# Earlier weight loads and a new order of steps in a two-block vision tower on eight cores

### Which function is being tuned?

```python
h = tokens(x) @ W.T                                  # patches of 768 pixels
h = h + attn0(layernorm(h))                          # fast-weight attention, keys and values of image 0
h = h + gelu(layernorm(h) @ in_w.T + in_b) @ out_w   # width 768
h = h + mixer(layernorm(h))                          # selective scan, 384 channels x 16 states:
#   state = exp(A * dt) * state + dt * B * u ; y = sum_n C_n * state_n ; gated, projected back
h = h + ffn(layernorm(h))                            # scale = 1 / mean(|w|): weights rounded to -1, 0, 1
```

### What does the change do?

The loads for the mixer and for the quantised network are issued behind the load of the second pair of patches, ahead of the third and fourth pair; before, they stood behind the fourth. Eleven small loads (convolution, biases, decay rates) move from SyncE's queue to ScalarE's, ahead of its first step, behind a wait for the first three loads. The first `rows` load waits for three more setup steps. All lists in `AT` are made anew. In the new order the two `qsum` steps stand at 97 and 131 (before: 111 and 117), the last step of the last scan unit at 1970 (before: 1888), and the last step of all at 2112 in both.

```diff
@@ AT: of 42 lists, all made anew, four are shown @@
-    quant=[166, 182, 225, 229, 111, 117, 147, 151, 153, 154, 155, 160, 162, 172, 175, 179],
+    quant=[28, 46, 173, 218, 97, 131, 181, 185, 186, 187, 188, 189, 209, 210, 252, 255],
-    mixer0=[245, 247, 248, 252, 246, 250, 251, 258, 249, 255, 257, 261, 264, 267, 268, 269, 273, 271, 285, 272, 286],
+    mixer0=[229, 234, 238, 241, 230, 236, 239, 242, 231, 237, 240, 243, 244, 245, 283, 263, 266, 389, 417, 533, 551],
-    rows0=[275, 276, 277, 278, 279, 280, 281, 282],
+    rows0=[294, 304, 314, 335, 360, 382, 404, 438],
-    back13=[1920, 2015, 2022, 2028, 2031, 2033, 2039, 2038, 2043, 2047, 2052, 2059, 2061, 2064, 2069, 2072, 2074, 2076, 2082, 2086, 2089, 2091, 2095, 2094, 2098, 2101, 2102, 2103, 2105, 2106, 2108, 2110, 2111, 2112],
+    back13=[2002, 2016, 2017, 2019, 2020, 2023, 2025, 2035, 2028, 2029, 2037, 2038, 2040, 2046, 2050, 2060, 2062, 2066, 2067, 2069, 2080, 2083, 2085, 2082, 2086, 2090, 2091, 2092, 2100, 2102, 2108, 2109, 2111, 2112],
...
@@ -449,11 +449,7 @@
                         load(begun[1], [(wk, w_key), (wg, w_gate), (wv, w_value), (dec, dec_c.partition_broadcast(128)), (wq, w_query), (wo, w_outt)])
                     if (g, p) == (0, 1):
                         load(begun[2], [(wfi[0:DH], ffn_in[0:DH]), (wfi[DH:DH + 1], ffn_in[DH:DH + 1]), (wfo[:], ffn_out)])
-                    elif (g, p) == (0, 3):
-                        load(begun[3], [(winp[:], w_inp), (cw[:], conv_w), (wxp[:, :, 0:R], w_xp[:, :, 0:R]), (wxp[:, :, BROW:PROWS], w_xp[:, :, R:]), (wdt[0:R, :], w_dt)])
-                        load(begun[3], [(wdt[R:R + 1, c * 128:(c + 1) * 128], b_dt[:, c:c + 1].rearrange("p c -> c p")) for c in range(IC)], allow_slow_non_contiguous=True)
-                        load(begun[3], [(cvec[:, i, :], v) for i, v in ((0, conv_b), (2, d_skip), (3, alpha), (4, fgate))])
-                        load(rates_loaded, [(rlog, a_log), (rpick, pick_c[R:R + N, 0]), (rgath, gather_c)])
+                        load(begun[3], [(winp[:], w_inp), (wxp[:, :, 0:R], w_xp[:, :, 0:R]), (wxp[:, :, BROW:PROWS], w_xp[:, :, R:]), (wdt[0:R, :], w_dt)])
                         load(begun[4], [(qraw, q_in), (qraw2, q_out), (identb[:], identb_c), (gin[:], g_in.partition_broadcast(TT)), (gout[:], g_out.partition_broadcast(TT)),
                                         (wop[:], w_op)])
                 elif name == "save":
@@ -468,6 +464,9 @@
                         sp.wait_ge(*done("save", s))
                         if s == 0:
                             sp.wait_ge(*done("qw", 1, 2))
+                            sp.wait_ge(*done("m", J - 2))
+                            sp.wait_ge(*done("arow", J * NR - 1))
+                            sp.wait_ge(*done("brow", J * NR - 1))
                     if s:
                         sp.wait_ge(*done("cmul" if which else "dbu", last_unit(s - 1, IC - 1) - N + ROWS * (q + 1)))
                     sp.dma_start(bc[:, which, ROWS * q:ROWS * (q + 1), 0:width(s)],
@@ -741,6 +740,13 @@
         def _(act):
             for dst, src in ((mask[:], mask_c), (decp[:], decp_c)):
                 act.dma_start(dst, src).then_inc(begun[2], 16)
+            act.wait_ge(begun[0], W_X0)
+            for dst, src in ((cw[:], conv_w), *((cvec[:, i, :], v) for i, v in ((0, conv_b), (2, d_skip), (3, alpha), (4, fgate)))):
+                act.dma_start(dst, src).then_inc(begun[3], 16)
+            for c in range(IC):
+                act.dma_start(wdt[R:R + 1, c * 128:(c + 1) * 128], b_dt[:, c:c + 1].rearrange("p c -> c p"), allow_slow_non_contiguous=True).then_inc(begun[3], 16)
+            for dst, src in ((rlog, a_log), (rpick, pick_c[R:R + N, 0]), (rgath, gather_c)):
+                act.dma_start(dst, src).then_inc(rates_loaded, 16)
             for name, *key in order:
                 if name == "x0turn":
                     act.wait_ge(*done("x0tr"))
```

More of the change, by code:

```diff
@@ L161 @@
 AT = dict(
-    setup=[0, 1, 9, 11, 12, 13, 14, 17, 18, 20, 23, 22, 28, 30, 33, 35, 32, 36, 27, 40, 34, 38, 39, 37, 42, 59, 61, 41, 44, 62, 65, 43, 46, 64, 67, 45, 48, 66, 69, 47, 50, 68, 71, 49, 52, 70, 73, 51, 54, 72, 75, 53, 56, 74, 77, 55, 58, 78, 82, 87, 81, 85, 89, 93, 101, 84, 88, 92, 86, 91, 96, 100, 104, 90, 95, 98, 103, 106, 108, 112, 115, 105, 109, 113, 107, 116, 118, 121, 124, 110, 119, 120, 123, 126, 128, 133, 137, 125, 129, 131, 127, 132, 134, 136, 139, 231, 240, 242, 233, 241, 244],
@@ L163 @@
-    quant=[166, 182, 225, 229, 111, 117, 147, 151, 153, 154, 155, 160, 162, 172, 175, 179],
-    front00=[8, 10, 15, 19, 21, 24, 25, 26, 29, 60, 63, 114, 122, 140, 143, 144, 145, 146, 150, 156, 159, 163, 168, 176, 188, 184, 191, 190, 194, 197, 201, 203, 206, 207, 209, 211, 212, 216, 219],
-    back00=[1245, 1250, 1268, 1284, 1288, 1292, 1311, 1329, 1336, 1389, 1445, 1459, 1466, 1474, 1492, 1542, 1550, 1557, 1561, 1569, 1578, 1594, 1607, 1812, 1600, 1651, 1800, 1803, 1807, 1875, 1818, 1878, 1881, 1882, 1884, 1891, 1896, 1900, 1903, 1912, 1917],
@@ L178 @@
-    front13=[365, 974, 1018, 1032, 1057, 1060, 1063, 1080, 1091, 1093, 1097, 1101, 1112, 1115, 1119, 1123, 1124, 1133, 1136, 1142, 1183, 1186, 1195, 1202, 1200, 1207, 1211, 1220, 1229, 1252, 1255, 1267, 1274, 1279, 1286, 1318, 1322],
-    back13=[1920, 2015, 2022, 2028, 2031, 2033, 2039, 2038, 2043, 2047, 2052, 2059, 2061, 2064, 2069, 2072, 2074, 2076, 2082, 2086, 2089, 2091, 2095, 2094, 2098, 2101, 2102, 2103, 2105, 2106, 2108, 2110, 2111, 2112],
-    mixer0=[245, 247, 248, 252, 246, 250, 251, 258, 249, 255, 257, 261, 264, 267, 268, 269, 273, 271, 285, 272, 286],
@@ L181 @@
-    rows0=[275, 276, 277, 278, 279, 280, 281, 282],
-    gate0=[253, 256, 254, 260, 259, 263],
-    scan00=[291, 289, 2, 290, 310, 312, 315, 321, 330, 287, 3, 295, 311, 314, 322, 326, 337, 288, 4, 297, 317, 323, 328, 331, 341, 5, 316, 318, 327, 333, 339, 344, 6, 325, 345, 350, 354, 362, 368, 7, 329, 348, 353, 361, 367, 372, 335, 358, 360, 369, 371, 377, 355, 359, 366, 373, 376, 378, 363, 379, 384, 386, 394, 411, 370, 382, 385, 395, 399, 416, 374, 389, 393, 400, 407, 419, 387, 391, 397, 404, 413, 423, 392, 418, 429, 432, 436, 450, 401, 422, 434, 438, 440, 459, 405, 424, 437, 444, 446, 465, 433, 426, 442, 448, 453, 466, 470, 472],
@@ L184 @@
-    scan01=[431, 439, 447, 454, 456, 458, 473, 445, 451, 455, 461, 463, 478, 449, 460, 467, 474, 480, 482, 457, 471, 479, 483, 485, 491, 462, 476, 481, 487, 490, 494, 477, 486, 492, 495, 497, 503, 484, 489, 493, 499, 501, 505, 488, 498, 504, 507, 509, 510, 496, 502, 511, 516, 518, 525, 500, 514, 519, 526, 528, 535, 508, 522, 524, 537, 540, 552, 517, 523, 530, 538, 546, 556, 527, 531, 536, 544, 548, 561, 532, 533, 547, 550, 555, 564, 534, 543, 553, 559, 562, 569, 545, 549, 563, 566, 568, 576, 588, 603],
@@ L185 @@
-    scan02=[558, 551, 565, 574, 578, 580, 597, 560, 570, 577, 583, 585, 600, 567, 571, 582, 589, 595, 604, 579, 573, 587, 591, 599, 611, 584, 592, 598, 605, 613, 615, 594, 596, 610, 616, 620, 623, 601, 602, 614, 627, 633, 638, 607, 608, 619, 629, 637, 642, 617, 625, 645, 650, 653, 657, 624, 628, 648, 658, 661, 679, 631, 632, 651, 662, 667, 688, 652, 636, 660, 669, 672, 703, 663, 654, 668, 681, 683, 706, 666, 675, 680, 687, 690, 711, 670, 677, 686, 710, 714, 739, 689, 692, 702, 712, 719, 742, 750, 753],
@@ L186 @@
-    mixer1=[435, 443, 464, 468, 441, 452, 506, 512, 469, 475, 515, 521, 542, 554, 557, 581, 586, 593, 590, 609, 618, 621, 736, 746],
-    rows1=[575, 606, 612, 641, 643, 678, 695, 723],
-    gate1=[630, 635, 664, 673, 747, 812],
-    scan10=[696, 698, 713, 716, 705, 722, 726, 765, 699, 715, 725, 707, 728, 733, 774, 709, 729, 727, 718, 731, 738, 776, 732, 730, 720, 737, 741, 781, 748, 734, 743, 752, 758, 783, 749, 751, 756, 764, 767, 786, 771, 757, 769, 773, 775, 809, 778, 760, 777, 780, 784, 814, 787, 772, 782, 792, 795, 816, 789, 791, 785, 797, 803, 820, 790, 796, 788, 800, 806, 829, 801, 798, 794, 805, 808, 833, 819, 802, 815, 826, 832, 842, 822, 807, 818, 831, 837, 844, 823, 810, 824, 834, 841, 848, 828, 838, 840, 849, 854, 863, 870, 1290, 1302],
@@ L190 @@
-    scan11=[843, 835, 850, 845, 853, 861, 883, 855, 851, 846, 858, 869, 886, 857, 856, 864, 872, 876, 891, 859, 860, 866, 873, 879, 896, 862, 868, 878, 882, 888, 899, 871, 874, 880, 885, 893, 904, 889, 881, 890, 897, 903, 910, 895, 887, 894, 900, 908, 913, 898, 892, 906, 912, 917, 922, 901, 902, 909, 915, 921, 925, 905, 907, 919, 924, 929, 934, 911, 916, 923, 927, 933, 937, 914, 920, 931, 936, 941, 944, 918, 928, 935, 942, 947, 950, 926, 932, 939, 948, 953, 956, 930, 940, 945, 954, 959, 963, 987, 1294, 1306],
@@ L191 @@
```

(55 more changed lines are left out.)

12 lines of the change are left out of this document (removed).

### What did one profiled run look like?

The page is one execution under the profiler, slowest core; times in us unless marked ns, Lnnn a source line. Parts: engine busy times, 40 slices in busy tenths (PEclk is TensorE's granted clock), DMA queues, the critical chain, the costliest instruction groups (busy, mean ns, idle before and its releaser), DMA issues. The chain is left out here.

```text
span 566.7 us, 6815 instructions; the slowest of 8 cores (558.0 to 566.7 us)
## 1 busy us (share of the span) xinstructions
PE 450.0 (79%) x1941; PEld 306.3 (54%) x1941; DVE 428.0 (76%) x843; ACT 359.1 (63%) x732; POOL 288.6 (51%) x449
## 2 busy tenths in 40 slices
PE   2996399999897789989769899889768776783474
PEld 2985298958663545765346555555224432452243
DVE  0333163354989999879999699989898999977884
ACT  0232214368877778999686799768977953552452
POOL 0100022101656466755636275956577676777883
PEclk9998599999999799999979979959797985596555
DMA  8806303006930017400003940000451000000001
GB/s 201 244 0 128 91 1 98 0 1 176 281 142 1 1 52 194 138 10 1 1 0 92 242 191 1 1 2 4 149 170 70 2 0 0 2 13 12 18 6 39
DMA packets 18120, 39.30 MB, mean 69 GB/s; under 512 B 3633, under 2 KB 13521, under 8 KB 17986
## 3 DMA queue, kind: packets, MB, share of 16 engines
q1 hardware_dynamic: 17826, 38.76, 23.5%
q10 hardware_dynamic: 256, 0.10, 0.1%
HBM read 37.45 MB, written 1.40 MB: 69 GB/s over the span
## 5 line engine op out<-in xcount | busy, mean ns | idle before, releaser
L1233 POOL TENSOR_TENSOR ssm_mem<-ssm_mem 128x448 f32<-128x448 f32 (+1 forms) x192 | 179.4, 952 | 101.7 <-DVE ssm_mem L1096 51.7
L688 PE MATMUL bank<-ssm_mem,ident 128*128 128x448 f32 (+1 forms) x384 | 173.7, 577 | 34.8 <-POOL ssm_mem L1233 30.6
L1096 DVE TENSOR_TENSOR_SCAN ssm_mem<-bank,ssm_mem 128x452 f32<-128x452 f32 (+1 forms) x192 | 179.0, 967 | 7.1 <-ACT bank L865 4.5
L688 PEld LDWEIGHTS bank<-ssm_mem,ident 128*128 128x128 f32 x384 | 74.1, 213 | 110.7 <-POOL ssm_mem L1233 74.7
L865 ACT ACTIVATE bank<-ssm_mem,amat 128x448 f32<-128x448 f32 (+1 forms) x192 | 109.4, 581 | 15.4 <-DVE ssm_mem L1096 12.6
L1084 DVE TENSOR_TENSOR ssm_mem<-bank,ssm_mem 128x448 f32<-128x448 f32 (+1 forms) x192 | 99.8, 553 | 9.4 <-PE bank L688 8.9
L865 ACT ACT_TABLE_LOAD x38 | 48.8, 1283 | 1.0 <-DVE bank L1073 0.3
L1196 POOL TENSOR_TENSOR small<-small,nhalf 112x2 f32<-112x2 f32 (+1 forms) x24 | 17.9, 746 | 51.8 <-DVE small L1016 51.7
L661 PE MATMUL bank<-xT,winp 96*128 96x448 f32 (+1 forms) x96 | 38.3, 534 | 5.3 <-ACT xT L799 3.0
L1211 POOL TENSOR_TENSOR h<-h,xln 112x384 f32<-112x384 f32 (+1 forms) x8 | 7.2, 895 | 64.4 <-DVE xln L1042 64.4
L805 ACT ACTIVATE xln<-h,small 112x192 f32<-112x192 f32 x42 | 21.0, 540 | 27.3 <-POOL small L1197 27.0
(11 more groups left out here) (151 smaller groups left out, 703.4 us busy)
## 6 DMA issues: line engine op xcount, KB each, us to landing
ssm_mem<-rows_scratch SPq DMA_DIRECT2D x16, 896.0 KB, 18.4
ssm_mem<-rows_scratch SPq DMA_DIRECT2D x16, 672.0 KB, 4.4
front_mem<-in_xt SPq DMA_DIRECT2D x6, 672.0 KB, 8.1
out_tiles<-h SPq DMA_DIRECT2D x6, 168.0 KB, 2.1
ssm_mem<-in_q_in SPq DMA_DIRECT2D x1, 768.0 KB, 7.4
front_mem<-in_xt SPq DMA_DIRECT2D x2, 336.0 KB, 7.1
ssm_mem<-in_x0t SPq DMA_DIRECT2D x1, 588.0 KB, 6.6
wtok<-in_w_tok SPq DMA_DIRECT2D x1, 576.0 KB, 7.3
```

Source lines behind the costliest of these rows:

```text
L688: pe.matmul(images(bank[:, YBANK, :], s), ident[:], carried(st[:, i % STBUF, :], s)[:, :, 1:], start=n == 0, stop=n == N - 1).then_inc(sem ...
L1096: dve.tensor_tensor_scan(st[:, i % STBUF, 0:n], bank[:, i % RATES, 0:n], st[:, i % STBUF, 0:n], 0.0, ALU.mult, ALU.add).then_inc(sems[name ...
L1233: pool.tensor_tensor(part, part, images(bc[:, 1, n, :], s), ALU.mult).then_inc(sems[name], 1)
```

### What were the times without the change?

| what | before |
|---|---|
| time, median of 3 runs | 565.32 us (563.87 to 582.07) |
| the profiled execution: its own time, span of its slowest core (6) | 568.63 us, 566.7 us |
| spans of the eight cores | 558.0 to 566.7 us |
| busy: PE, DVE, ACT, POOL | 450.0 (79%), 428.0 (76%), 359.1 (63%), 288.6 (51%) us |
| DMA in the first two of 40 slices (14.2 us each) | 201 and 244 GB/s |
| DMA in slices three and four | 0 and 128 GB/s |
| sizes of all loads up to the last quantised one, in the new order of issue, with the first two pairs of patches | 8.2 MB |
| first and last start of a scan (DVE, L1096) | 139.8 and 495.8 us |
| scan, one of 192 (DVE, L1096) | 967 ns |

### Did it help?

The kernel now needs 5.0% less time.

The changed kernel takes 535.59 us (median of 4 runs, 534.92 to 537.0) against 564.6 us for the kernel before on the same chip: a ratio of 0.950, interval 0.946 to 0.954. One of the four runs of the kernel before, 582.07 us, was in a slower state and is left out of the ratio. The prediction was 546 us, in a range of 532 to 558.

What follows compares the result with a forecast made beforehand. TensorE was taken to set the pace up to the first scan at 139.8 us, VectorE after it. 565.3 - 15.2 (TensorE idle) - 1.5 (slow matmuls) - 3 (tail) = 545.6; predicted 546 us, range 532 to 558.

Steps and rivals of the forecast that it cites:

- The tail: Behind the last scan: back work moves into the scan stage's 24.6 us of idle VectorE, counted as 3 us saved.
- The hole in the front: Before the first scan: loads issued at about 20 us end ScalarE's wait for quantised weights, removing 15.2 us of TensorE idle time.
- 1.5 us of slow matmuls: Right behind the front's hole: about 1.5 us saved on TensorE matmuls that ran at the low clock.
- shift the end nearly one to one: From the first scan on VectorE sets the pace, so moving the scans' start moves the kernel's end nearly as much.
- the term of 16.7 us: Front, before the first scan: 15.2 us of TensorE idle time and 1.5 us of low-clock matmuls removed.
- The small loads: ScalarE's queue, around 14 to 20 us: issuing them costs some 6 us while ScalarE is idle, so nothing or 1 us.
- The risk to the other side: Scan stage: steps ahead of unready scan steps double idle VectorE from 24.6 to some 50 us, about 571 us; slower 0.05.

### Why was the prediction right in sum and wrong in its parts?

**The main cause.** The gain comes from the new order of steps. The order alone, with the old loads and two small setup steps (`ratepick` and `ratediag`, which prepare the decay rates) put back to a late place, took 536.94 us (ratio 0.948); the whole change took 535.59 us (0.950). The new order puts back work into gaps that VectorE had during the scans. VectorE's idle time between the first and the last scan fell from 24.6 to 5.9 us (medians of the eight cores), the stretch kept its length (351.6 and 352.6 us), and the tail behind the last scan fell from 70.8 to 44.5 us. The rows of VectorE's output step, one for each of the fourteen token tiles, show what moved. They are from the tail of core 4, first before, then after (columns: shapes, count, busy us, mean ns, idle before us and releaser):

```profile
L1166 DVE SCALAR_TENSOR_TENSOR h<-bank,small_b,h 112x192 f32<-112x192 f32 x14 | 5.2, 408 | 2.5 <-PE bank L736 2.5
```

```profile
L1172 DVE SCALAR_TENSOR_TENSOR h<-bank,small_b,h 112x192 f32<-112x192 f32 x10 | 3.7, 408 | 0.5 <-PE bank L735 0.5
```

Before, all fourteen tiles, those of the first group of images too, were finished behind the last scan. After, four were finished during the scans. Of the gain of 32 us in the median spans (560.8 to 528.8 us), the tail gives 26.3, the earlier first scan 8.3, and the scans take 1.0 back; medians don't add up to the last microsecond.

**The tail.** The prediction said that back work would move into the scan stage, which had 24.6 us of idle VectorE, and counted 3 us. The mechanism and the idle time were read rightly; the size, for which the prediction gave no working, was wrong by more than 20 us: 26.3 us were measured. This is the step that failed. The rows had the larger number: 51.8 us of VectorE work stood in a tail of 70.9 us on the slowest core, and the work that moved out of it saved more than its own time. On the slowest cores 16.6 us of work moved and 26.5 us of time went; the other 9.9 us were time in which VectorE stood idle in the tail (19.1 us before, 9.2 after). The direct test agrees: with the lists of the back steps exchanged between the two kernels, and only the few gate and mixer steps moved that the dependencies ask for, the tail went from 70.8 to 44.1 us in the old kernel and from 44.5 to 70.8 us in the new one. The exchanges also show that this isn't to be had alone. The new back lists in the old order lengthened the scans by 52.6 us, and the kernel took 591.54 us. Some gate steps had moved in that kernel too, but on its slowest core 22 of 56 us of longer scans had come up ahead of the first of them; how the rest divides isn't shown.

**The hole in the front.** The prediction said that ScalarE's wait for the quantised weights, 15.76 us, holds up TensorE for 15.23 us, and that loads issued at 20 us remove this and 1.5 us of slow matmuls. In the old order this is right (the loads were issued from 10.03 to 26.91 us, and on core 6 TensorE's busy time up to the first scan fell by 2.9 us, from 111.73 to 108.80): with the loads alone changed, the first scan started 17.0 us earlier and the kernel took 549.39 us in place of 565.84, so a shift of the first scan does shift the end nearly one to one. In the change itself the first scan started only 8.3 us earlier. The prediction took the two parts of the change one by one, as if the new order kept the old front, and that failed: the term of 16.7 us was twice what came of it. With the old loads, and `ratepick` and `ratediag` late, the new order had shrunk the hole to 7.7 us where it had been 13.8 us on the same core, and it brought a wait of its own, 4.1 us for `ratediag`; so the early loads were worth only 6.5 us in it. With the early loads, the first scan starts at 121.7 us in the old order, at 128.2 us in the new one with `ratepick` late, and at 130.4 us in the change. So the new order gave away 8.7 us of what the early loads bring in the old one, 2.2 of them by the early place of `ratepick`; whether the old front lists would go with the rest of the new order wasn't tried.

**The small loads.** The prediction said that they cost ScalarE some 6 us while it is idle, so nothing or 1 us. On the slowest core ScalarE was issuing them for 10.7 us, from 9.47 to 20.14 (on core 4 for 6.8 us), which cost it little (its first setup copy started at 21.47 us, and at 21.50 on the slowest core before; with the loads alone changed, TensorE waited for it 2.1 us longer on the slowest core than on the others), but they land late: the 64 KB of `gather_c` needed 16.4 us from issue to landing in place of 3.5. The new order asks for them at place 28, in `ratepick`, and TensorE stood still for 9.16 us on the slowest core. With that step and its reader put back to places 171 and 172, just ahead of the next step that needs them, the kernel took 530.43 us, 5 us less than the change. The prediction looked at the time to issue a load, not at what is in flight beside it. The Trainium skill bears on this in "DMA: Bandwidth & Descriptors", section "Issuing engines are not separate DMA queues": loads started by several engines end on the same 16 DMA engines and interleave, and a second issuer saves only the time to issue. The landing times here agree: 3.5 us where the load was issued ahead of the large quantised loads, 16.4 us where it was issued beside them, with 190 to 230 GB/s in flight; and a load of 72 KB (`wdt`) that SyncE issued itself in that stretch, at 15.43 us, took 16.5 us, so small loads came late on either queue.

**The risk to the other side.** The prediction named idle VectorE during the scans that doubles from 24.6 to 50 us, with 571 us. The change did the reverse, but both exchanges of back lists ran into it: 41.0 us of idle time and 572.09 us with the old back lists in the changed kernel, 58.3 us and 591.54 us with the new ones in the kernel before.

**The sum.** 19.7 us were expected and 29 were measured, within the range but near its low end. The front gave 8.3 us of its 16.7, and the tail 26.3 of its 3. The two errors have opposite signs, so it is luck that the sum looks better than its terms.

### What carries over to other kernels?

Where a tail behind the last step of the busiest engine holds that engine's own work, and the stage ahead has idle time on it, that work can be worth more than its duration: 16.6 us of work moved took 26.5 us off here. Judge an order of in-order engines as a whole: the same back lists gave a tail of 44 us in both kernels, but only one of them could take the moved work without new waits. After loads are moved, look for the first step that reads each of them, small ones too, and place it by the time of landing beside the large transfers, not by the time of issue.

### What did the runs show of the hardware?

- A 64 KB load took 3.5 us from issue to landing when it stood ahead of the large quantised loads, and 16.4 to 17.4 us when it was issued on ScalarE's queue while SyncE's queue had large loads in flight (190 to 230 GB/s). Loads of 1.5 KB took 12.9 to 17.2 us there, as long as one of 768 KB beside them (17.2 us). A load of 72 KB on SyncE's own queue in the same stretch took 16.5 us.
- The granted clock of TensorE (1.00 is 2.4 GHz, 0.50 its lower level of 1.2 GHz) was 0.58 in the 15 us of the old hole, and 0.67 from 27 to 40 us in the change, which has the new one; with the early step put back it was 1.00 in that stretch, and TensorE was busy in all 13 us of it.
